# Sparse attention: weighted index scores divided anew between ScalarE, GpSimd and VectorE, with a second score buffer

### Which function is being tuned?

```python
# x: (2, 2048, 128)
        qkv = x @ w_qkv.T + b_qkv
        Q, K, V = jnp.split(qkv, 3, axis=-1)
        Q, K = (_rope(Q), _rope(K))
        iq = (x @ w_iq.T + b_iq).reshape(B, S, IDX_HEADS, IDX_DIM)   # 4 heads of 64
        ik = x @ w_ik.T + b_ik
        iw = x @ w_iw.T + b_iw
        head_scores = jax.nn.relu(jnp.einsum('bqhd,bkd->bhqk', iq, ik))
        index_scores = jnp.einsum('bhqk,bqh->bqk', head_scores, iw)
        _, top_idx = jax.lax.top_k(index_scores, 32)
        ... # attn_bias: 0 at the 32 chosen keys of each row, -inf elsewhere
        logits = jnp.einsum('bqd,bkd->bqk', Q, K) * scale + attn_bias
        attn = jax.nn.softmax(logits, axis=-1)
        attn_out = jnp.einsum('bqk,bkd->bqd', attn, V)
        return attn_out @ w_o.T + b_o
```

### What was edited?

ScalarE now weights six units of a tile, those of three heads, and GpSimd sums all six with the tie-breaking ramp. The sums go straight into a score buffer, of which there are now two, used by turns. VectorE adds only the two units of the fourth head. GpSimd makes a tile's first four sums once VectorE has added the last units of the tile ahead of it, and the last two only after the mask of that tile is made (the counter `cut`). The order of work on TensorE and ScalarE is changed with it: the first two units of a tile's scores are made and rectified two tiles ahead, the last two stand in front of the last logits, `attend` begins after the first half of the transposed probabilities, and `finish_rows` comes after the last maximum. The loops of GpSimd and VectorE take two tiles a turn, that of ScalarE four.

```diff
@@ -2466,7 +2466,10 @@
     w = g.w3
     UNITS = 2 * IH
     HALVES = 2
-    FIRST = 4
+    EARLY = 3
+    STEPS = 6
+    FREE = 4
+    LATE = UNITS - STEPS
...
-        score = s.sb("score", [P, SEQ])
+        score = s.sb("score", [P, 2, SEQ])
...
-        first_weights = s.sb("first_weights", [P, 2])
+        early_weights = s.sb("early_weights", [P, EARLY])
...
+        def side(half):
+
+            return slice(half * HALF, (half + 1) * HALF)
+
...
             def take_weights(n):
-                nc.gpsimd.tensor_copy(first_weights[:, :], iw[:, bass.ds(n, 1), 0:2].rearrange("p a h -> p (a h)"))\
+                nc.gpsimd.tensor_copy(early_weights[:, :], iw[:, bass.ds(n, 1), 0:EARLY].rearrange("p a h -> p (a h)"))\
                     .then_inc(weights_in.sem, 1)
...
             def take_queries(n):
+                pool.wait_ge(logits.sem, logits.free(n))
...
-            def break_ties(n):
-                for half in range(HALVES):
-                    part = relu[:, half, :]
-                    pool.wait_ge(weighed.sem, weighed.ready(FIRST * n + half))
-                    nc.gpsimd.tensor_tensor(part, part, tiebreak[:, half * HALF:(half + 1) * HALF], ALU.add).then_inc(pooled.sem, 1)
-
-            def add_second_head(n):
-                for half in range(HALVES):
-                    part = relu[:, half, :]
-                    pool.wait_ge(pooled.sem, pooled.ready(FIRST * n + half))
-                    pool.wait_ge(weighed.sem, weighed.ready(FIRST * n + 2 + half))
-                    nc.gpsimd.tensor_tensor(part, part, relu[:, 2 + half, :], ALU.add).then_inc(pooled.sem, 1)
-
-            def ahead_of(n, at_last=False):
-
-                pool.wait_ge(scored.sem, scored.ready(UNITS * n + UNITS - 1))
-                last_pair(n + 1)
-                pool.wait_ge(logits.sem, logits.free(n))
+            def sum_units(n, par, units):
+
+                for k in units:
+                    part = score[:, par, side(k % HALVES)]
+                    pool.wait_ge(weighed.sem, weighed.ready(STEPS * n + k))
+                    if k >= HALVES:
+                        pool.wait_ge(summed.sem, summed.ready(STEPS * n + k - HALVES))
+                    nc.gpsimd.tensor_tensor(part, relu[:, k, :], part if k >= HALVES else tiebreak[:, side(k)], ALU.add)\
+                        .then_inc(summed.sem, 1)
+
+            def body(n, par, ahead=2):
                 take_queries(n)
-                pool.wait_ge(weighed.sem, weighed.ready(FIRST * n + 3))
-                take_weights(n + 1)
-                break_ties(n + 1)
-                if not at_last:
+                if ahead > 1:
                     pool.wait_ge(scored.sem, scored.ready(UNITS * (n + 1) + 3))
                     first_pair(n + 2)
-                add_second_head(n + 1)
+                if ahead > 0:
+                    pool.wait_ge(masked.sem, masked.free(n + 1))
+                    pool.wait_ge(added.sem, added.ready(LATE * n + LATE - 1))
+                    sum_units(n + 1, 1 - par, range(FREE))
+
+                    pool.wait_ge(cut.sem, cut.ready(n))
+                    sum_units(n + 1, 1 - par, range(FREE, STEPS))
+                if ahead > 1:
+                    pool.wait_ge(scored.sem, scored.ready(UNITS * (n + 1) + UNITS - 1))
+                    last_pair(n + 2)
+                    pool.wait_ge(weighed.sem, weighed.ready(STEPS * (n + 1) + STEPS - 1))
+                    take_weights(n + 2)
 
             first_pair(0)
             last_pair(0)
             take_weights(0)
-            break_ties(0)
             pool.wait_ge(scored.sem, scored.ready(3))
             first_pair(1)
-            add_second_head(0)
-            with pool.Fori(0, N - 2) as n:
-                ahead_of(n)
-            ahead_of(N - 2, at_last=True)
-            pool.wait_ge(logits.sem, logits.free(N - 1))
-            take_queries(N - 1)
+            sum_units(0, 0, range(STEPS))
+            pool.wait_ge(scored.sem, scored.ready(UNITS - 1))
+            last_pair(1)
+            pool.wait_ge(weighed.sem, weighed.ready(STEPS - 1))
+            take_weights(1)
+            body(0, 0)
+            with pool.Fori(0, (N - 4) // 2) as i:
+                body(2 * i + 1, 1)
+                body(2 * i + 2, 0)
+            body(N - 3, 1)
+            body(N - 2, 0, ahead=1)
+            body(N - 1, 1, ahead=0)
 
@@ -2613,46 +2628,51 @@
                     last.then_inc(prob_t.sem, 1)
 
             def attend(n):
-                pe.wait_ge(prob_t_kept.sem, prob_t_kept.ready(2 * n + 1))
-                for k in range(N):
-                    last = nc.tensor.matmul(p_l[:, 0:P], v[:, k, :], probt[:, k * P:(k + 1) * P],
-                                            start=(k == 0), stop=(k == N - 1))
+                for half in range(2):
+                    pe.wait_ge(prob_t_kept.sem, prob_t_kept.ready(2 * n + half))
+                    for k in range(half * N // 2, (half + 1) * N // 2):
+                        last = nc.tensor.matmul(p_l[:, 0:P], v[:, k, :], probt[:, k * P:(k + 1) * P],
+                                                start=(k == 0), stop=(k == N - 1))
                 last.then_inc(attended.sem, 1)
 
             def project(n):
                 pe.wait_ge(o_kept.sem, o_kept.ready(n))
                 nc.tensor.matmul(p_l[:, P:2 * P], ot[:, :], w["o"], start=True, stop=True).then_inc(projected.sem, 1)
 
-            def body(n, behind=True, ahead=True):
-                if ahead:
-                    pe.wait_ge(first_queries.sem, first_queries.ready(n + 1))
-                    score_units(n + 1, range(2))
+            def body(n, behind=True, ahead=2):
+                if ahead > 0:
+                    score_units(n + 1, (2, 3))
                 if behind:
                     transpose_probs(n - 1)
-                if ahead:
-                    score_units(n + 1, range(2, FIRST))
+                    attend(n - 1)
+                if ahead > 0:
+                    pe.wait_ge(last_queries.sem, last_queries.ready(n + 1))
+                    score_units(n + 1, (4, 5))
                 if behind:
-                    attend(n - 1)
+                    project(n - 1)
                 pe.wait_ge(queries.sem, queries.ready(n))
                 take_logits(n, (2, 3)).then_inc(late_logits.sem, 1)
+                if ahead > 0:
+                    score_units(n + 1, (6, 7))
                 take_logits(n, (1,))
-                if behind:
-                    project(n - 1)
 
                 pe.wait_ge(finished.sem, finished.free(n))
                 take_logits(n, (0,)).then_inc(logits.sem, 1)
-                if ahead:
-                    pe.wait_ge(last_queries.sem, last_queries.ready(n + 1))
-                    score_units(n + 1, range(FIRST, UNITS))
+                if ahead > 1:
...
             pe.wait_ge(last_queries.sem, last_queries.ready(0))
-            score_units(0, range(FIRST, UNITS))
+            score_units(0, range(4, UNITS))
+            pe.wait_ge(first_queries.sem, first_queries.ready(1))
+            score_units(1, (0, 1))
             body(0, behind=False)
-            with pe.Fori(1, N - 1) as n:
+            with pe.Fori(1, N - 2) as n:
                 body(n)
-            body(N - 1, ahead=False)
+            body(N - 2, ahead=1)
+            body(N - 1, ahead=0)
...
@@ -2664,19 +2684,18 @@
             def rectify(n, units):
                 for k in units:
                     act.wait_ge(scored.sem, scored.ready(UNITS * n + k))
-                    if k < HALVES:
-                        act.wait_ge(added.sem, added.free(FIRST * n + k))
-                    elif k < FIRST:
-                        act.wait_ge(pooled.sem, pooled.free(FIRST * n + k))
+                    if k < STEPS:
+                        act.wait_ge(summed.sem, summed.free(STEPS * n + k))
                     else:
-                        act.wait_ge(added.sem, added.free(FIRST * n + k - FIRST))
+                        act.wait_ge(added.sem, added.free(LATE * n + k - STEPS))
                     nc.scalar.activation(relu[:, k, :], p_s[:, k % 2, :], ACT.Relu).then_inc(rectified.sem, 1)
 
-            def weigh(n, h):
+            def weigh(n, h, halves=(0, 1)):
                 act.wait_ge(weights_in.sem, weights_in.ready(n))
-                for k in range(HALVES * h, HALVES * h + HALVES):
+                for half in halves:
+                    k = HALVES * h + half
                     act.wait_ge(rectified.sem, rectified.ready(UNITS * n + k))
-                    nc.scalar.activation(relu[:, k, :], relu[:, k, :], ACT.Copy, scale=first_weights[:, h:h + 1]).then_inc(weighed.sem, 1)
+                    nc.scalar.activation(relu[:, k, :], relu[:, k, :], ACT.Copy, scale=early_weights[:, h:h + 1]).then_inc(weighed.sem, 1)
 
             def exponentials(n):
                 act.wait_ge(masked.sem, masked.ready(n))
@@ -2693,40 +2712,62 @@
                 act.wait_ge(attended.sem, attended.ready(n))
```

(153 more changed lines are left out.)

### What did one profiled run look like?

One profiled execution on the slowest core, in us unless ns is written; L12 is line 12 of the kernel. 1 busy time (PEld: TensorE's weight loads), 2 busy tenths in 40 slices (PEclk: granted clock), 3 DMA queues, 4 the chain that ended last, 5 costly groups with the idle time before them and its releaser, 6 DMA issues. The chain is left out here.

```text
span 2208.1 us, 27409 instructions
## 1 busy us (share of the span) xinstructions
PE 1559.0 (71%) x6887; PEld 1089.8 (49%) x6887; DVE 1574.8 (71%) x4023; ACT 1107.1 (50%) x1676; POOL 837.7 (38%) x740
## 2 busy tenths in 40 slices
PE   3879954848584996657276887848677888867572
PEld 3357742324432774355154565635555665644551
DVE  6227858476621784777976999998559999985778
ACT  2416633643231663325426787846256777843254
POOL 1646860140065686202124544523134545422011
PEclk9979987979687998768679999989789999988686
DMA  7322325000012232000010000000000000000001
GB/s 279 121 76 70 101 100 206 1 0 0 1 41 79 68 102 94 39 1 1 0 38 1 0 0 0 0 0 0 0 1 0 0 0 0 0 0 1 1 0 38
DMA packets 39515, 80.67 MB, mean 37 GB/s; under 512 B 13328, under 2 KB 21520, under 8 KB 38800
## 3 DMA queue, kind: packets, MB, share of 16 engines
q1 hardware_dynamic: 29072, 56.61, 7.2%
q0 software_dynamic: 9216, 19.02, 2.6%
q10 hardware_dynamic: 1152, 4.19, 0.5%
HBM read 39.64 MB, written 40.14 MB: 36 GB/s over the span
## 5 line engine op out<-in xcount | busy, mean ns | idle before, releaser
L2598 PE MATMUL ea_p_s<-e_ikt,ea_iqs 128*128 128x512 f32 x1024 | 284.0, 420 | 53.8 <-ACT ea_relu L2673 46.2
L2673 ACT ACTIVATE ea_relu<-ea_p_s 128x1024 f32<-128x1024 f32 x256 | 250.8, 1027 | 92.6 <-PE ea_p_s L2598 85.6
L2598 PEld LDWEIGHTS ea_p_s<-e_ikt,ea_iqs 128*128 128x128 f32 x1024 | 183.9, 191 | 137.8 <-ACT ea_relu L2673 79.6
L2544 POOL TENSOR_TENSOR ea_relu<-ea_relu,e_tiebreak 128x1024 f32<-128x1024 f32 x64 | 150.6, 2376 | 251.2 <-ACT ea_relu L2679 251.2
L2759 DVE MAX8 ea_cand<-ea_score 128x8 f32<-128x64 f32 x1024 | 180.7, 264 | 7.7 <-DVE ea_score L2752 7.7
L2604 PE MATMUL ea_p_l<-e_kt,ea_qs 128*128 128x512 f32 x256 | 123.2, 605 | 39.6 <-DVE g_x L2822 39.6
L2551 POOL TENSOR_TENSOR ea_relu<-ea_relu 128x1024 f32<-128x1024 f32 x64 | 150.6, 2377 | 0.8 <-ACT ea_relu L2679 0.8
L2679 ACT ACTIVATE ea_relu<-ea_relu,ea_first_weights 128x1024 f32<-128x1024 f32 x128 | 140.1, 1151 | 0.4 <-POOL ea_first_weights L2534 0.4
L2612 PE MATMUL ea_p_l<-g_ident,ea_prob 128*128 128x128 f32 x512 | 73.1, 304 | 83.5 <-ACT ea_prob L2683 83.5
L2618 PE MATMUL ea_p_l<-ea_probt,e_v 128*128 128x128 f32 x1024 | 126.6, 284 | 6.0 <-ACT ea_probt L2690 4.5
L2618 PEld LDWEIGHTS ea_p_l<-ea_probt,e_v 128*128 128x128 f32 x1024 | 121.1, 197 | 16.4 <-ACT ea_probt L2690 16.2
(11 more groups left out here) (711 smaller groups left out, 4209.4 us busy)
## 6 DMA issues: line engine op xcount, KB each, us to landing
x_slots<-early_zeros SPq DMA_DIRECT2D x16, 650.0 KB, 7.4
y_rows<-early_zeros SPq DMA_DIRECT2D x16, 512.0 KB, 11.5
ae_rows<-x_slots SPq DMA_DIRECT2D x8, 650.0 KB, 5.4
ce_rows<-x_slots SPq DMA_DIRECT2D x8, 650.0 KB, 5.2
ae_weights<-w_top SPq DMA_DIRECT2D x16, 256.0 KB, 2.9
ce_weights<-w_top SPq DMA_DIRECT2D x16, 256.0 KB, 2.8
g_x<-x SPq DMA_DIRECT2D x4, 512.0 KB, 6.0
af_w1t<-w1t_top SPq DMA_DIRECT2D x1, 2048.0 KB, 8.8
```

The source lines that it names most:

```text
L2544: nc.gpsimd.tensor_tensor(part, part, tiebreak[:, half * HALF:(half + 1) * HALF], ALU.add).then_inc(pooled.sem, 1)
L2598: last = nc.tensor.matmul(p_s[:, k % 2, c * GROUP:(c + 1) * GROUP], iqs[:, h, :], ikt[:, part, at:at + GROUP], start=(part == 0), stop=(pa ...
L2673: nc.scalar.activation(relu[:, k, :], p_s[:, k % 2, :], ACT.Relu).then_inc(rectified.sem, 1)
```

### How long did it take before?

| what | value |
|---|---|
| time, median of 3 runs | 2211.88 us (2207.74 to 2216.18) |
| the profiled execution, its own time | 2209.9 us |
| its span in the trace | 2208.1 us |
| VectorE (DVE) busy in the span | 1574.8 us, 71% |
| TensorE (PE) busy | 1559.0 us, 71% |
| ScalarE (ACT) busy | 1107.1 us, 50% |
| GpSimd (POOL) busy | 837.7 us, 38% |
| first and last start of the exponential of a tile | 1205.6 and 1984.1 us |

### Did it help?

Change in run time: -1.1%.

The changed kernel takes 2188.59 us (median of 4 runs, 2184.31 to 2191.87), against 2213.47 us before on the same chips: ratio 0.989, 95% interval 0.9863 to 0.9917. It is about 25 us faster, 1.1%. The forecast was 2176 us with a range of 2148 to 2212 us.

What follows compares the result with a forecast made beforehand. VectorE bounds the kernel before, ScalarE after: 19.0 us of work plus 1.2 us of waits gives about 20.2 us a tile, saving 30 x 1.16 = 35 us, hence 2176 us, range 2148 to 2212 us.

Steps and rivals of the forecast that it cites:

- VectorE bounds the steady part, and two additions come off its path: Steady sparse attention: VectorE is busiest at 91.00 of 100 us; moving two additions removes about 2.5 us a tile.
- The period falls by 1.16 us to 20.2 us: Steady tiles: period falls from 21.36 to about 20.2 us, saving 35 us over 30 intervals of two batches.
- the new narrowest engine: ScalarE in steady tiles: two added weightings of 1.15 us bring its work to about 19.0 us a tile.
- 1.2 us for its waits on transposes and scores: ScalarE per tile: estimated waits for transposes after the exponential and scores two tiles ahead, near VectorE's present 0.83 us.
- The two sums that GpSimd makes between the mask and VectorE's additions cost little: GpSimd's last two sums: 4.75 us squeezed into some 3.8 us, costing little since only the second addition needs the second.
- The fill of each batch stays as it is: Start of each batch: its fill, like the retried tiles, was to stay unchanged by the change.
- The strongest way to a slower kernel: Two score units before the last logits delay mask and exponential; 0.6 us more per tile, about 2230 us; slower 0.14.

### Why was the prediction right, and where its sum was not?

The main cause of the measured 25 us is that two of VectorE's four 1.28 us additions per tile are gone, and VectorE is the engine that sets the pace; most of the time so freed goes into waits of VectorE behind GpSimd. Per tile about 2.5 us of work is gone. In its place come 1.2 us in the two additions that stayed (2 x (1863 - 1279) ns) and 0.6 us in the one-column flag instruction behind the maxima (median 946 against 325 ns). What is left, 0.7 us, is what the tile's period shows: 21.34 us before, 20.57 after, and VectorE is 91% busy in both.

The whole span adds up as follows. From the first to the last exponential of a batch it is 345.8 and 318.2 us before (1205.6 to 1551.4, 1665.9 to 1984.1) and 328.8 and 306.1 us after (1211.6 to 1540.4, 1654.0 to 1960.1), so the 30 intervals gave 29 us, the last interval of each batch more than those in the middle (22.0 to 19.1 us). The start of the first batch took back 6 us; the stretch between the batches and the rest behind the last exponential are 0.9 and 1.6 us shorter. That is the 25.6 us between the two spans.

- *VectorE bounds the steady part, and two additions come off its path.* Right. With the new order, the second score buffer and the longer loops, but with two heads weighted as before, the kernel took 2209.6 us, ratio 0.998 (0.997 to 1.000). The gain needs the additions moved.
- *The period falls by 1.16 us to 20.2 us, which over 30 intervals saves 35 us.* The intervals saved 29 us; a steady tile took 20.57 us, and the reason was another one. I took ScalarE for the new narrowest engine, with 19.0 us of work, and guessed 1.2 us for its waits on transposes and scores. ScalarE did wait, 1.7 us a tile, but for GpSimd's copy of the weights, 52.3 us in all. With two buffers for the weights, copied a tile sooner, that wait was gone and the kernel took 2172.7 us; so 16 us lay there, more than the 12 us by which the gain fell short of the forecast. ScalarE was not the narrowest engine: of 20.57 us it worked 17.8 (86.61%), VectorE 18.7 (91.15%). That the sum of 19.0 and a guessed 1.2 us came within 0.4 us of the measured period is luck.
- *The two sums that GpSimd makes between the mask and VectorE's additions cost little, as only the second addition needs the second sum.* This is the step that failed. It counted semaphores and not the shared access to SBUF. The first addition, which needs only the first sum, began at 1355.60 us beside the second sum and took 2.46 us instead of 1.28; behind it GpSimd's cast of the queries and its copy of the weights took 1.39 and 1.18 us, in all. With the additions replaced by reductions of the same 1024 columns that read a single SBUF operand (the fourth head left out), the first took 1.22 us beside the same sum, the cast and the copy beside the second took 0.40 and 0.19 us, and the kernel 2144.5 us with 19.09 us a tile. The Trainium skill (page "SBUF — State Buffer", section "Who interferes with whom") gives this rule for a VectorE instruction with two SBUF inputs against a GpSimd instruction that reads SBUF, and says that a VectorE instruction with one SBUF input outside the 2-port modes stays clear; by that rule, the traces agree on both.
- *The fill of each batch stays as it is.* This failed too, at the first batch. The first tile's maxima begin at 1196.61 us against 1190.96, and its exponential at 1211.6 against 1205.6. Counted from GpSimd's first cast of queries (1170.71 us against 1169.94) the exponential comes after 40.9 us instead of 35.7. With the new order but two heads weighted as before it comes after 37.7 us, so some 2 us belong to the new order and 3 us to the third head, whose two sums the first tile now waits for.
- *The strongest way to a slower kernel: the logits come late, and TensorE, VectorE and ScalarE pass their waits on to each other.* Not seen. In the stretch from 1200 to 1440 us VectorE waited for TensorE 0.5 us in all. Another way to a slower kernel does exist: when GpSimd made all six sums in one run, the mask took 3.40 us in the mean instead of 1.28, and the kernel 2230.0 us, ratio 1.0085 (1.0055 to 1.0115). So that two sums are held back until the mask is made is what makes the change pay. The granted clock in that kernel was also lower, 0.93 in 1300 to 1400 us against 1.00, and its transposes took 363 ns against 298; how much of its 41 us over the changed kernel comes from that wasn't separated.

The prediction was thus right in direction and range, and wrong about which engine stays the narrowest and which waits take the gain. Left open: how the 44 us between the changed kernel and the one with reductions divide between the additions and the copies behind them, since both go at once; the weights in two buffers gave 16 us by themselves, which leaves some 28 us for the rest if the two add up. Also open is whether the third head would have brought the same in the old order of work. The chance of adding without a second SBUF operand and with a true result wasn't tried.

### What carries over to other kernels?

When work moves from VectorE to GpSimd, list for both engines what runs beside what, and which of VectorE's instructions there read two operands from SBUF or are a mask like the one here; each may wait for a whole GpSimd instruction, however small it is itself. Place the GpSimd work beside instructions that these runs show unharmed (maxima, reductions, the logits read from PSUM), keep small copies that another engine waits for ahead of long sums, and price the move by what VectorE's remaining instructions will take. The busy share doesn't show such waits: VectorE was 90 to 92% busy from 1300 to 1400 us in all six kernels, between 2144.5 and 2230.0 us. The same form's mean duration before and after (1279 and 1863 ns) does.

### What did the runs show of the hardware?

In these traces a wait between VectorE and GpSimd does not show as idle time but as a longer instruction. A one-column instruction of 0.21 us took 0.95 and 1.47 us when a 2.4 us sum was running, and the mask of 1.28 us took up to 3.50 us:

```profile
1355.77 10.40 POOL L2556 TENSOR_TENSOR ea_score<-ea_relu,ea_score 128x1024 f32<-128x1024 f32 x4 [0.57 <-ACT ea_relu L2695]
1359.05 1.47 DVE L2798 SCALAR_TENSOR_TENSOR ea_unsure<-ea_after,ea_eighth,ea_best 128x1 f32<-128x1 f32 x1
1360.44 3.47 DVE L2803 TENSOR_SCALAR ea_prob<-ea_score,ea_best 128x2048 f32<-128x2048 f32 x1
```

These lines are of the timeline of the kernel that makes all six sums in one run. The span maxima (260 ns each beside the sums, 264 before) and the masked logits (1.22 us beside them) were not held up at all, and GpSimd's sums themselves kept 2.38 to 2.39 us in the mean wherever the mask was kept away from them; where it wasn't, the last four of a tile took 2.58.
